# Four attention and expert layers in one launch: one root for a doubled norm, routed results turned a slot earlier, weight splits and tables moved, routing in single pieces

## Reference, cut to what the change touches

Four layers follow one another, each an attention over a 77-row context and a feed-forward network. The change touches the second layer's gated network, the routed network of the third and fourth layers, and the doubled layer norm ahead of the fourth layer's wide attention (8 heads of 128).

## Time and profile before

| | |
|---|---|
| median of 3 runs | 1500.09 us (1498.86 to 1502.78) |
| the profiled execution | 1497.62 us, span 1495.8 us |
| PE (matmul) busy | 1283.9 us, 86% |
| DVE / ACT / POOL busy | 965.5 / 776.0 / 616.2 us |
| mean granted TensorE clock | 0.937 of full speed |

### The profile page before, as it was taken

The page is one execution under the profiler, slowest core; times in us unless marked ns, Lnnn a source line. Parts: engine busy times, 40 slices in busy tenths (PEclk is TensorE's granted clock), DMA queues, the critical chain, the costliest instruction groups (busy, mean ns, idle before and its releaser), DMA issues.

```text
span 1495.8 us, 22038 instructions
## 1 busy us (share of the span) xinstructions
PE 1283.9 (86%) x7109; PEld 1027.4 (69%) x7109; DVE 965.5 (65%) x2110; ACT 776.0 (52%) x1485; POOL 616.2 (41%) x921
## 2 busy tenths in 40 slices
PE   4889899699899899998987992799989999866993
PEld 3655567455688678875655991688878888756993
DVE  4535578845566556685556783677877777664763
ACT  2334667256455445543354681566656666434662
POOL 7622332503116555332165356533342343422564
PEclk9789999999999999999998996899999999987997
DMA  5130232111814557201323775460000000314963
GB/s 162 35 96 3 65 120 99 43 27 59 243 58 167 195 182 268 99 22 43 134 86 110 256 291 197 133 170 1 1 17 1 1 17 1 134 53 149 391 250 91
DMA packets 106417, 167.19 MB, mean 112 GB/s; under 512 B 10945, under 2 KB 76155, under 8 KB 105663
## 3 DMA queue, kind: packets, MB, share of 16 engines
q1 hardware_dynamic: 55423, 133.33, 25.9%
q10 hardware_dynamic: 45888, 23.52, 5.7%
q0 software_dynamic: 4992, 8.94, 1.7%
HBM read 103.82 MB, written 52.89 MB: 105 GB/s over the span
## 4 chain that ended last, share of the span: by engine, by line
PE 59%; DVE 14%; POOL 12%; issue 6%; DMA 4%; ACT 3%; SPq 1%; POOLq 0%; ACTq 0%; DVEq 0%
PE psum L2158 10%; PE psum L2160 9%; PE psum L2159 9%; PE psum L2405 5%; PE psum L2643 3%; DMA shared<-in_f_dram 2%; PE psum L2548 2%; PE psum L2358 2%; PE psum L2359 2%; PE psum L2550 2%; PE psum L2549 2%; POOL slots_dram L1024 2%; PE psum L2746 1%; PE psum L2748 1%; PE psum L2747 1%
## 5 line engine op out<-in xcount | busy, mean ns | idle before, releaser
L1136 POOL TENSOR_SCALAR shared<-shared,xstat 128x589 f32<-128x589 f32 x128 | 97.8, 765 | 224.8 <-DVE xstat L2011 224.4
L1920 DVE TENSOR_TENSOR hhl<-psum,hhl 128x512 fp32r<-128x512 f32 x208 | 141.6, 684 | 35.3 <-ACT hhl L1361 34.7
L1425 ACT ACTIVATE hhl<-psum 128x512 fp32r<-128x512 f32 (+1 forms) x160 | 95.3, 596 | 108.2 <-PE psum L2643 108.0
L1916 DVE TENSOR_TENSOR psum<-act_out,psum 128x512 f32<-128x512 f32 x128 | 89.0, 695 | 96.4 <-PE psum L2160 89.4
L2158 PE MATMUL psum<-xh,wl 128*128 128x512 f32 x336 | 139.1, 414 | 12.4 <-POOL wl L1002 9.2
L1349 ACT ACTIVATE act_out<-psum 128x512 f32<-128x512 f32 x128 | 76.6, 599 | 132.1 <-PE psum L2160 131.7
L1793 DVE TENSOR_REDUCE topneg<-psum 128x8 f32<-128x616 f32 x96 | 76.0, 796 | 102.0 <-PE psum L2359 101.4
L2016 DVE TENSOR_TENSOR hhl<-psum,hhl 128x512 fp32r<-128x512 f32 (+1 forms) x160 | 110.1, 688 | 44.3 <-ACT hhl L1425 43.3
L2159 PE MATMUL psum<-xl,wh 128*128 128x512 f32 x336 | 134.6, 401 | 0.0
L2160 PE MATMUL psum<-xh,wh 128*128 128x512 f32 x336 | 134.4, 400 | 0.0
L1053 POOL DMA_INDIRECT y_dram<-blocks_f x92 | 91.7, 997 | 98.8 <-ACT blocks_f L1469 79.2
(11 more groups left out here) (433 smaller groups left out, 3871.4 us busy)
## 6 DMA issues: line engine op xcount, KB each, us to landing
w3late<-w_dram SPq DMA_DIRECT2D x24, 768.0 KB, 8.7
w3late<-w_dram SPq DMA_DIRECT2D x34, 512.0 KB, 7.3
abkb<-w_dram SPq DMA_DIRECT2D x18, 768.0 KB
w_dram<-shared SPq DMA_DIRECT2D x16, 768.0 KB, 5.0
slots_dram<-late ACTq DMA_DIRECT2D x1, 9792.0 KB, 36.7
slots_dram<-tops ACTq DMA_DIRECT2D x1, 9792.0 KB, 36.7
blocks_f<-slots_dram SPq DMA_DIRECT2D x46, 144.0 KB, 5.9
late<-in_f_dram SPq DMA_DIRECT2D x8, 768.0 KB, 5.7
```

Of the source, the lines that this page charges most:

```text
L1136: g.tensor_scalar(xprob[m % XS], xprob[m % XS], xrd[:, z], 1.0, ALU.mult, ALU.mult).then_inc(x_norm, 1)
L1920: v.tensor_tensor(hl[k % 4], h_bank(f, k), hh[k % 4].bitcast(f32), ALU.subtract).then_inc(f.h_ready, 1)
```

```diff
         for f in FFNS:
-            f.turns = turn_plan(f) if f is not F2 else {}
+            f.turns = turn_plan(f) if f is not F2 else {10: [("back", 0)], 14: [("back", 1)], 17: [("back", 2)]}
             for b in range({F0: B + 1, F1: 1, F2: 0}[f]):
...
                 place(plan, n + 11, ("l", b))
-                place(plan, n + 15, ("c", b))
+                place(plan, n + 18, ("c", b))
             return plan
...
 
-        AHEAD = {F1.U + j: r for j, r in enumerate(([0, 1], [2, 3], [4], [5], [6], [7]))}
+        AHEAD = {F1.U - 1: [0, 1]} | {F1.U + j: [j + 2] for j in range(NE - F1.U)}
 
...
                         spread_routes(f, b)
+                if f is F1:
+                    sp.wait_ge(x_upd, B * (f.nth + 1))
+                    ahead(f.U - 1)
                 for e in range(f.U, f.E):
...
                     if f is F1:
-                        if e == f.U:
-                            sp.wait_ge(x_upd, B * (f.nth + 1))
-                        for n in AHEAD[e]:
-                            if n:
-                                store_split(n - 1)
-                            load_raw(n)
+                        ahead(e)
                 if f is F1:
                     store_split(NE - 1)
+
+            def ahead(e):
+                for n in AHEAD[e]:
+                    if n:
+                        store_split(n - 1)
+                    load_raw(n)
 
...
 
-            def rsqrt(dst, var, v, h, t, half):
-
-                st.link(g.tensor_scalar(v, var, EPS, 0.0, ALU.add, ALU.add))
+            def rsqrt(dst, var, v, h, t, half, twice=False):
+
+                if twice:
+                    st.link(g.tensor_scalar(v, var, 1.0 + EPS, EPS * EPS, ALU.mult, ALU.add))
+                else:
+                    st.link(g.tensor_scalar(v, var, EPS, 0.0, ALU.add, ALU.add))
                 g.tensor_scalar(h, v, -0.5, 1.0, ALU.mult, ALU.mult)
...
                 pool.wait_ge(mv_ready, NB * n + b + 1)
-                rsqrt(rstd[:, c], mv[:, c, 1], vpe[:, c], nhv[:, c], rtmp[:, c], nhalf[:, c])
+                rsqrt(rstd[:, c], mv[:, c, 1], vpe[:, c], nhv[:, c], rtmp[:, c], nhalf[:, c], n == 6)
                 if n == 7:
...
 
-                if n == 6:
-                    again()
-                    st.link(g.tensor_tensor(rstd[:, c], rstd[:, c], rstd2[:, c], ALU.mult))
                 dst = xn[:, c, :]
...
                     return
-                st.link(g.tensor_tensor(out=dst, in0=x[:, c, :], in1=bcast(mv[:, c, 0], D, 2), op=ALU.subtract))
+                if (n, b) == (6, 0):
+                    pool.wait_ge(cmv_ready, 2)
+                else:
+                    st.link(g.tensor_tensor(out=dst, in0=x[:, c, :], in1=bcast(mv[:, c, 0], D, 2), op=ALU.subtract))
                 g.tensor_tensor(out=dst, in0=dst, in1=bcast(rstd[:, c], D, 2), op=ALU.mult
...
 
-            def send_rows(f, b, t):
-                if t == 0:
+            def send_rows(f, b, t, which=(0, 1)):
+                if t == 0 and which[0] == 0:
                     pool.wait_ge(row_ready, f.b0 + b + 1)
...
                         pool.wait_ge(slots_zero, 16 * (f.s + 1))
-                for k in range(2):
+                for k in which:
                     g.indirect_dma_start(
...
                 pool.wait_ge(t_ready, UL * (l + 1))
+                if f is F1:
+                    for n in AHEAD[f.U - 1]:
+                        split_ahead(n)
                 for e in range(f.U, f.E):
...
                     enter(7, m // 32 - 1)
-                if 20 <= m % 32 < 20 + TB and m > 32:
-                    send_rows(F3, m // 32 - 1, m % 32 - 20)
+                if 22 <= m % 32 < 22 + 2 * TB and m > 32:
+                    send_rows(F3, m // 32 - 1, (m % 32 - 22) // 2, (m % 2,))
             enter(7, 3)
...
                         block_high(k // 2 + 2)
-                    if k % 2 and 0 <= (k - 7) // 2 < NBLK:
-                        weigh((k - 7) // 2)
+                    if k % 2 == (1 if f.gated else 0) and 0 <= (k - 6 - k % 2) // 2 < NBLK:
+                        weigh((k - 6 - k % 2) // 2)
                 all_results_sent(act, f)
...
             def order_routes(f, b):
+                order_above(b)
+                order_ranks(f, b)
+
+            def order_above(b):
                 c = tiles(b)
...
                 st.link(v.tensor_tensor(above, above, tied, ALU.add))
+
+            def order_ranks(f, b):
+                c = tiles(b)
                 st.link(v.tensor_reduce(rank[:, c, :], above, AX.X, ALU.add))
...
                             place_rows(R2, b, bank(7))
+                    if f is F2 and k == 13:
+                        block_tables(R2)
                     for s in f.result_at.get(k, []):
...
                     for what, b in f.turns.get(k, []):
-                        if what == "back" and k < f.end:
+                        if what == "back" and f is F2:
+                            add_shared(b)
+                        elif what == "back" and k < f.end:
                             add_back(f.nth, b, bank(7))
...
                     results(b)
+                    if b == 0:
+                        dve.wait_ge(mv_ready, NB * 6 + 1)
+                        v.tensor_tensor(xn[:, tiles(0), :], x[:, tiles(0), :], bcast(mv[:, tiles(0), 0], D, 2),
+                                        ALU.subtract).then_inc(cmv_ready, 1)
                 x_scale(0)
...
                         if what == "l":
-                            order_routes(F3, b)
+                            order_above(b)
+                    for what, b in WPLAN.get(n - 3, []):
+                        if what == "l":
+                            order_ranks(F3, b)
                     for what, b in WPLAN.get(n, []):
...
                             add_back(WIDE_NTH, b, bank(7))
-                    for what, b in WPLAN.get(n - 3, []):
+                    for what, b in WPLAN.get(n - 4, []):
                         if what == "l":
...
                 feed(FFNS[l], attention(l))
-            block_tables(R2)
-            for b in range(NB):
-                add_shared(b)
+            add_shared(3)
             blocks(R2)
...
                         turn_in(k // 2 + 2)
-                    if k % 2 and 0 <= (k - 7) // 2 < NBLK:
-                        turn_out((k - 7) // 2)
+                    if k % 2 == (1 if f.gated else 0) and 0 <= (k - 6 - k % 2) // 2 < NBLK:
+                        turn_out((k - 6 - k % 2) // 2)
 
...
                 feed(FFNS[l], attention(l))
-            for b in range(NB):
-                turn_back(F2, b)
+            turn_back(F2, 3)
             pe.wait_ge(med_lo, 1)
```

## The result

The changed kernel takes 1478.65 us (1478.29 to 1481.73, 4 runs) against 1501.43 us of the kernel before beside it (1498.86 to 1503.5): a ratio of 0.9851, 95% interval 0.9832 to 0.9871, so 22.8 us less, inside the forecast range. The profiled executions have spans of 1495.8 and 1476.5 us, 19.3 us apart.

What follows compares the result with a forecast made beforehand. TensorE was taken to set the end where the change acts, except in a few seams. Terms 9 + 3 + 4.5 - 1 + 4 = 19.5 us, taken as 18 us, gave 1482 us, range 1474 to 1491.

Steps and rivals of the forecast that it cites:

- Weights split ahead: Gated network: GpSimd's splits of two later experts move to its idle stretch, ending TensorE's 9.2 us wait; 9 us gained.
- The wide attention: Wide attention: single sends take most of an 8.2 us wait, later counts meet another user of the bank; 4 us gained.
- The earlier turn of routed results: Routed blocks: weighing results a slot earlier shortens the drain perhaps 1 us but may stall TensorE; together -1 us.
- the strongest way to a slower kernel: Routed blocks: 1 us stalls in all 23, with shared expert's slots growing, undo all gains: about 1505 us; slower 0.03.
- The shared expert: Behind the shared expert: of 10.9 us of tables and turn-and-adds, one turn and add, about 1.9 us, remains; 3 us kept.
- One root: Norm before the wide attention: second root and subtraction leave the chain, VectorE subtracting under the first root; 4.5 us gained.

## Why the prediction came out: the total held, three of its terms did not

**What made the kernel faster.** Two edits carry it. Sending routed rows one transfer at a time in the wide attention is worth 9 to 12 us: with pairs of sends put back alone, the ratio to the kernel before went from 0.985 to 0.993 (11.3 us), and TensorE waited 8.4 us for GpSimd's normalisation again. Splitting two routed experts ahead in GpSimd's idle stretch is worth 7 to 10 us: with that alone undone, the single wait for split weights was back at 8.2 us, the stage was 10.3 us longer and the ratio 0.990. The norm of a norm brings 4.4 us, by the trace alone. Against them stands the earlier turn of routed results, which costs 7.5 us: with the turn alone made late again the ratio fell to 0.980.

**Weights split ahead: forecast 9 us, measured 10.7 us in the traces.** The prediction let GpSimd split two routed experts in its idle stretch, ahead of the splits that TensorE needs, and took TensorE's wait for split weights as gone. The step held: the wait of 9.2 us went, and no other wait of that stage grew. The rest, TensorE's busy time of 243.03 us before and 241.49 us after, is the clock. In the run that undid the edit TensorE waited 8.2 us, and in the 4.81 us behind the wait its granted clock was 0.57, for the first 3.1 us 0.50, which is the lower of its two levels (1.2 GHz): matmuls of 512 columns started 0.43 us apart, against 0.23 us at a clock of 1.00. That costs 2.1 us, and 8.2 + 2.1 us is the stage's loss there. The Trainium skill's "TensorE: Matmul & The Clock Gate", section "Back-to-back issue gap", gives about N / 1.2 ns from one matmul to the next at the lower clock, by which 427 ns is the estimate for 512 columns; the trace's 0.43 us agrees.

**The wide attention: forecast 4 us, measured 13.5 us.** The prediction held that pairs of sends on GpSimd delay the normalisation that TensorE waits for, 8.2 us, and that single sends take most of that. For the 5.1 us that TensorE waited at the counts it expected the later counts to meet another user of the bank, and it then counted 4 us in all. The mechanism was right, the size was off, and this is the term that was mis-sized most. The single sends took all of the 8.2 us: a tile had cost GpSimd 3.3 us with two sends, and costs 2.0 to 2.1 us with one, under the 3 us that the stage has for a tile (390.1 us by 128 tiles). The wait at the counts went too, and 2.1 us of it came back, as TensorE now waits 7.0 us instead of 4.9 us for the low part of the values. These waits make 11.2 of the 13.5 us; TensorE's busy time was 2.8 us shorter, and its other waits some 0.5 us longer. The busy time also moved by 3.3 us between two runs with the same code in this stage (358.96 and 362.27 us), so its part is not shown to be the change's. The counts moved later are worth 3 us by their waits, and no run separates that from nothing.

**The earlier turn of routed results: forecast a loss of 1 us, measured 8.5 us.** The prediction set a drain shorter by 1 us against waits of TensorE for VectorE's copy of a block's result. This step failed, though the prediction named it as the strongest way to a slower kernel. It took waits of 1 us in each of 23 blocks as unlikely, and its sum left 2 us for all of them; the changed kernel had waits of up to 1.3 us in 11 of them, 6.9 us in all. Before, TensorE ran these blocks almost without a gap (15.00 us busy in each 15 us from 840 to 900 us), so it could not lose a wait in idle time. VectorE works out the indices of two blocks in every second block, and its program had them ahead of the copy that the turn waits for. With the copy put first and the earlier turn kept, eleven waits became one and the stage took 96.2 us, against 103.4 us in the changed kernel and 95.7 us with the later turn. And the expected shortening of the drain was small: from TensorE's last weights matmul to the statistics it took 904.9 to 921.1 us before and 903.5 to 919.1 us after, 16.2 and 15.6 us. The chain there runs through GpSimd's scatters, 1.29 us apart, which an earlier turn does not shorten.

**The shared expert: forecast 3 us, measured 1.5 us.** The prediction moved the tables and three of four turn-and-adds from behind the shared expert into its slots, and kept 3 us for what these slots and the first rows would not take back. The serial tail went, but TensorE's waiting did not shrink: the stretch less TensorE's busy time is 11.7 us before and 11.5 us after. TensorE now waits 3.25 us at step 13 for the low part that stands behind the tables on VectorE, and 2.67 us behind the expert for the first rows. When those rows land is set by GpSimd: its last send began at 809.01 us, the loads were issued at 811.35 us, and the first turn of rows began at 813.75 us. What the stretch lost is busy time of TensorE (31.10 to 29.85 us), at a mean granted clock of 0.86 before and 0.91 after. In the five runs with one thing altered elsewhere the stretch was up to 0.8 us longer than in the changed kernel, so 0.7 to 1.5 us were gained; no run undid this edit alone.

**One root: forecast 4.5 us, measured 4.4 us.** The stretch from the statistics to the transposes fell from 10.18 to 5.74 us. VectorE's subtraction (919.16 us, 0.69 us) ended long before GpSimd's product began at 923.25 us. That product took 1.50 us, where it took 1.05 us before. And 0.9 us of the gain came back right behind the stretch: from its end to the first product of the wide attention it took 3.47 us before and 4.32 us after. No run undid this edit alone.

**The total.** 19.5 us were summed, 18 us taken, and 22.8 us measured by the medians (19.3 us by the two profiled executions). That the total is nearer than its parts is luck: the loss in the routed blocks was 7.5 us larger than forecast, the gain in the wide attention 9.5 us larger, and the two errors nearly cancel. Without the earlier turn the kernel would have come out at about 1472 us (an estimate from the ratio of 0.980), just below the forecast range.

## What to carry to other kernels

When a consumer is moved one step earlier, look at what stands ahead of its producer in the producer's own program, and not only at when the producer's input is ready; on an engine without gaps there is no slack to take the wait. Side work on an engine that feeds the bottleneck is judged by the longest delay between two of its deliveries: a send, or two, behind a tile is the difference between 2.1 and 3.3 us a tile, with 3 us to spend. When serial work is moved under an engine's slots, add up that engine's waits afterwards: here the tail went and the waiting stayed. A wait of TensorE was worth its length and up to about 2 us more, where the granted clock fell behind it.

## What the runs showed of the hardware

The same wait of TensorE was followed by either clock. In the kernel before, TensorE ran at a granted clock of 1.00 behind two waits of 2.5 us (from 1110 and 1205 us on), and at 0.50 behind one of 3.2 us (1300.5 to 1304.1 us). With pairs of sends put back alone, waits of 2.6, 2.5 and 3.2 us were each followed by a lower clock, 0.52, 0.55 and 0.56 over 3.58 us. In the changed kernel a wait of 2.1 us was followed by a clock of 1.00 at 1087 us, and by one of 0.52 over 2.91 us at 1178 us. A wait of some 2.5 us can thus cost its length, or its length and about half of 3.58 us behind it, some 4 us.

On GpSimd an indirect send of 128 rows takes 0.97 us (median) with 0.3 us between two, and a power of a 128x4 tile 1.0 us where a product of the same tile takes 0.2 us. In the kernel before the second root took 3.5 us (925.40 to 928.93 us): 1.0 us its power, the rest a row of such small steps.
